# Edge counts: sources as TensorE weights with narrow target windows, and ScalarE sharing the one-hots of the other count

**Trace summary.** One profiled execution on the slowest core, in us unless ns is written; L12 is line 12 of the kernel. 1 busy time (PEld: TensorE's weight loads), 2 busy tenths in 40 slices (PEclk: granted clock), 3 DMA queues, 4 the chain that ended last, 5 costly groups with the idle time before them and its releaser, 6 DMA issues.

```text
span 1302.4 us, 16475 instructions
## 1 busy us (share of the span) xinstructions
PE 1034.0 (79%) x5239; PEld 703.3 (54%) x5239; DVE 689.3 (53%) x1856; ACT 323.8 (25%) x509; POOL 36.8 (3%) x42
## 2 busy tenths in 40 slices
PE   2699799788687999789768657797766469999677
PEld 1477445344333677567555543676535357777455
DVE  6767889777745677740231496313674531111361
ACT  0000000265454344311110033212674112111110
POOL 5000000000000000000000031000000000000100
PEclk9999899899999899979979769898788769999778
DMA  7000000000000000001100000021000001122001
GB/s 251 6 1 1 1 1 0 1 1 0 1 1 0 1 1 1 2 25 57 49 0 1 1 1 1 25 59 46 1 1 1 1 1 57 59 62 64 17 17 36
DMA packets 13758, 27.53 MB, mean 21 GB/s; under 512 B 1540, under 2 KB 3808, under 8 KB 13320
## 3 DMA queue, kind: packets, MB, share of 16 engines
q1 hardware_dynamic: 13704, 26.80, 6.8%
HBM read 26.15 MB, written 0.64 MB: 21 GB/s over the span
## 4 chain that ended last, share of the span: by engine, by line
PE 66%; DVE 23%; ACT 5%; issue 3%; DMA 1%; DVEq 1%; SPq 0%; ACTq 0%
PE PS L1000 12%; PE PS L1026 12%; PE PS L741 8%; PE PS L928 6%; DVE hid_all L1392 3%; PE PS L813 3%; DVE big L1509 2%; PE PS L721 2%; PE PS L1082 2%; PE PS L744 2%; PE PS L715 2%; PE PS L917 2%; PE PS L1198 2%; ACT big L437 1%; PE PS L864 1%
## 5 line engine op out<-in xcount | busy, mean ns | idle before, releaser
L741 PE MATMUL PS<-hid_all 128*125 128x500 bf16 (+1 forms) x544 | 173.5, 399 | 9.8 <-DVE hid_all L1392 9.0
L1000 PE MATMUL PS<-XT,wtile 128*128 128x500 f32 (+1 forms) x576 | 167.8, 435 | 2.6 <-DVE big L1655 1.8
L1026 PE MATMUL PS<-wtile,hid_all 128*125 128x256 f32 x720 | 167.5, 380 | 0.6 <-ACT hid_all L544 0.6
L1392 DVE TENSOR_SCALAR hid_all<-node_iota,id 128x625 bf16<-128x625 f16 (+3 forms) x560 | 151.3, 354 | 31.1 <-PE PS L744 24.7
L1026 PEld LDWEIGHTS PS<-wtile,hid_all 128*125 128x125 f32 x720 | 129.7, 188 | 19.2 <-ACT hid_all L544 0.9
L1000 PEld LDWEIGHTS PS<-XT,wtile 128*128 128x128 f32 x576 | 98.9, 193 | 74.9 <-issue 68.0
L1669 DVE TENSOR_TENSOR hid_all<-hid_all,big 128x625 f32<-128x625 f32 x48 | 39.0, 812 | 162.1 <-ACT hid_all L544 162.1
L744 PE MATMUL PS<-hid_all 128*125 128x125 bf16 (+1 forms) x544 | 121.7, 224 | 0.0
L544 ACT ACTIVATE hid_all<-PS,cols 128x625 f32<-128x625 f32 x72 | 56.3, 784 | 255.0 <-PE PS L1000 188.0
L741 PEld LDWEIGHTS PS<-hid_all 128*125 128x125 bf16 (+1 forms) x544 | 75.9, 140 | 78.9 <-DVE hid_all L1392 45.9
L928 PE MATMUL PS<-big 125*125 125x257 f32 x384 | 108.1, 392 | 0.1
(11 more groups left out here) (378 smaller groups left out, 1323.8 us busy)
## 6 DMA issues: line engine op xcount, KB each, us to landing
wtile<-in_wffn SPq DMA_DIRECT2D x72, 256.0 KB, 2.6
rows<-in_rows SPq DMA_DIRECT2D x1, 1728.5 KB, 16.0
wmat<-in_wmat SPq DMA_DIRECT2D x1, 1483.0 KB, 14.0
rows<-in_rows SPq DMA_DIRECT2D x1, 1300.0 KB, 15.9
X<-in_x SPq DMA_DIRECT2D x1, 625.0 KB
out_x<-X SPq DMA_DIRECT2D x1, 625.0 KB
wout<-in_wout SPq DMA_DIRECT2D x1, 512.0 KB, 17.2
big<-in_idxrow SPq DMA_DIRECT2D x2, 156.2 KB
```

The costliest lines, as they stand in the source:

```text
L741: mm(PS[0:P, m, 0:500], w, onehot[0:rows_, u, 0, 0:500], start=False, stop=False, skip_group_check=True)
L1000: ins = mm(wide(2 * (u % 2))[:, c0:c1, :], wtile[:, u, h * 128:h * 128 + 128], XT[:, h, c0 * P:c1 * P], start=(h == 0), stop=(h == 1 and n ...
L1026: ins = mm(yv(j), src[:, u % 2, j * P:j * P + P], wtile[:, u, 256:512], start=first and j % 2 == 0, stop=False, skip_group_check=True)
L1392: ins = v.tensor_scalar(onehot[0:rows_, u, sd, n0:n1], node_iota[0:rows_, n0:n1], ids[0:rows_, sd, ds(t, 1)], None, ALU.is_equal)
```

**Timings so far.**

| | before |
|---|---|
| median of 3 runs | 1305.9 us (1298.35 to 1309.92) |
| profiled execution: its own time, span | 1304.15 us, 1302.4 us |
| busy: PE, DVE, ACT, POOL | 1034.0, 689.3, 323.8, 36.8 us |
| chain that ended last: PE, DVE, ACT | 66%, 23%, 5% |
| first and last one-hot of the two counts (L1392) start at | 42.7 us, 239.4 us |
| the two copies of counts by ACT (L418) on the chain | 2.25 us at 159.12, 2.24 us at 240.26 |

**Reference program.**

```python
# second list, the graph attention that picks experts (Nc nodes, HEADS = 4, NUM_EXPERTS = 4)
e = leaky_relu(a_src[src] + a_dst[dst], 0.2)
e_max = segment_max(e, dst)
ee = exp(e - e_max[dst])
alpha = ee / (segment_sum(ee, dst)[dst] + 1e-16)
agg = segment_sum(h[src] * alpha[:, :, None], dst) + b_gat
# first list, for example
agg = segment_sum(dinv[src] * dinv[dst] * h[src], dst)
```

**Patch.**

- The second count takes 13 rounds, 104 tiles. Sources are the weights, in all five node tiles, and only a window of targets (`NEAR2`, one for each round) is streamed, so the counts come out as [source, target]; the users of C2 and C2T swap. A target outside its window is sent through the path of leftovers, which has 256 + 104 tiles and runs only if there is one; decoding of the leftovers moves into that path.
- In the first count ACT makes the source one-hot of every fourth tile, as Relu(1 - (id - iota)^2) in two instructions; DVE copies counts of two node tiles out, ACT the other three.
- In the gather PE spreads the id rows of chunk t+2 ahead of the products of chunk t, not behind them. In the edge loop that follows, one small turn comes an iteration later.
- In the attention DVE multiplies the exponentials of all four heads.
- In FFN 1 and 2 the first two up-projections come before the gates are spread.

```diff
-ROUNDS = 15
+ROUNDS = 13
 TOP = 8 * ROUNDS
 
 
-def usual_node_tiles2(r):
-
-    lo = (375, 250, 125, 125)[r // 8] if r < 32 else 0
-    hi = 625 if r < 40 else 500 if r < 64 else 375 if r < 80 else 250 if r < 104 else 125
-    return list(range(lo // P, hi // P))
+NEAR2 = [(400, 625), (324, 616), (244, 592), (168, 556), (64, 500), (12, 468), (0, 412), (0, 372), (0, 324), (0, 280),
+         (0, 220), (0, 176), (0, 120)]
+NREST = NT2 + TOP
...
-            for h in range(2):
-                pool.wait_ge(S["gat_exp"], h + 1)
-                zh = big[0:P, h, :].rearrange("p (j n) -> p j n", j=J)
-                g.tensor_tensor(zh, zh, C2T[:], ALU.mult).then_inc(S["gat_mul_pool"], 1)
...
+            def fourth_onehot(i, u, first):
+
+                s.activation(gap16[:, u, :], node_iota[0:P, :], ACT.Square, scale=-1.0, bias=id1[0:P, 0, ds(4 * i + 3, 1)]
+                             ).then_inc(S["gap_ready"], 1)
+                act.wait_ge(S["gap_ready"], i + 1)
+                if not first:
+                    act.wait_ge(S["onehot_used"], TOP + 4 * i)
+                s.activation(onehot[0:P, 3, 0, 0:N], gap16[:, u, :], ACT.Relu, scale=-1.0, bias=ones_col[0:P, :]
+                             ).then_inc(S["onehot_act"], 1)
+            fourth_onehot(0, 0, True)
+            fourth_onehot(1, 1, False)
+            with act.Fori(1, NT1 // 8) as i:
+                fourth_onehot(2 * i, 0, False)
+                fourth_onehot(2 * i + 1, 1, False)
             act.wait_ge(S["onehot_used"], TOP + NT1)
-            evacuate_counts(C1)
+            s.copy(C1[:, 0:3, 0:500], PS[0:P, 0:3, 0:500])
+            s.copy(C1[:, 0:4, 500:625], PS[0:P, 5, 0:500].rearrange("p (m c) -> p m c", m=4)).then_inc(S["counts_out"], 1)
...
-            def count(t, u, rows_, nodes, ready="onehot_ready", used="onehot_used"):
-
-                pe.wait_ge(S[ready], t + 1)
+            def count(i, u, nodes):
+
+                t = 4 * i + u
+                pe.wait_ge(S["onehot_ready"], TOP + t + 1)
+                if u == 3:
+                    pe.wait_ge(S["onehot_act"], i + 1)
                 for m in nodes:
-                    w = onehot[0:rows_, u, 1, m * P:m * P + P]
-                    mm(PS[0:P, m, 0:500], w, onehot[0:rows_, u, 0, 0:500], start=False, stop=False,
+                    w = onehot[0:P, u, 1, m * P:m * P + P]
+                    mm(PS[0:P, m, 0:500], w, onehot[0:P, u, 0, 0:500], start=False, stop=False,
                        skip_group_check=True)
                     b, c = (5, m * P) if m < 4 else (6, 0)
-                    ins = mm(PS[0:P, b, c:c + P], w, onehot[0:rows_, u, 0, 500:625], start=False, stop=False,
+                    ins = mm(PS[0:P, b, c:c + P], w, onehot[0:P, u, 0, 500:625], start=False, stop=False,
                              skip_group_check=True)
-                ins.then_inc(S[used], 1)
+                ins.then_inc(S["onehot_used"], 1)
...
+            def count2(t, u, near, ready="onehot_ready", used="onehot_used"):
+                pe.wait_ge(S[ready], t + 1)
+                n0, n1 = near
+                for m in range(J):
+                    w = onehot[:, u, 0, m * P:m * P + P]
+                    if n0 < 500:
+                        e = min(n1, 500)
+                        ins = mm(PS[0:P, m, n0:e], w, onehot[:, u, 1, n0:e], start=False, stop=False,
+                                 skip_group_check=True)
+                    if n1 > 500:
+                        o = max(n0, 500)
+                        b, c = (5, m * P) if m < 4 else (6, 0)
+                        ins = mm(PS[0:P, b, c + o - 500:c + n1 - 500], w, onehot[:, u, 1, o:n1], start=False, stop=False,
+                                 skip_group_check=True)
+                ins.then_inc(S[used], 1)
             with pe.If(none_left < 1):
-                with pe.Fori(0, NT2 // 4) as i:
+                with pe.Fori(0, NREST // 4) as i:
                     for u in range(4):
-                        count(4 * i + u, u, 128, range(J), "rest_onehot", "rest_used")
-            with pe.If(even2 > 0):
-                for r in range(0, TOP, 8):
-                    with pe.Fori(r // 4, r // 4 + 2) as i:
-                        for u in range(4):
-                            count(4 * i + u, u, 128, usual_node_tiles2(r))
-            with pe.Else():
-                with pe.Fori(0, TOP // 4) as i:
+                        count2(4 * i + u, u, (0, N), "rest_onehot", "rest_used")
+            for r, near in enumerate(NEAR2):
+                with pe.Fori(2 * r, 2 * r + 2) as i:
                     for u in range(4):
-                        count(4 * i + u, u, 128, range(J))
+                        count2(4 * i + u, u, near)
...
 
                 for u in range(2):
                     t = 2 * i + u
+                    if not (isinstance(i, int) and i == 19):
+                        id_rows(t + 2, u, False)
                     pe.wait_ge(S["ids_onehot"], t + 1)
                     if not (isinstance(t, int) and t < 2):
                         pe.wait_ge(S["gT_sb"], t - 1)
                         ins = mm(PS[:, u, 0:500], tab16[:, sd, j, :],
                                  onehotT[:, u, sd, j, :], start=(n == 0), stop=(n == len(sides) - 1))
                     ins.then_inc(S["gathered"], 1)
-                    if not (isinstance(i, int) and i == 19):
-                        id_rows(t + 2, u, False)
                     if not (isinstance(t, int) and t < 1):
                         turn(t - 1, 1 - u)
 
...
+                if not first:
+                    edge_turn(k - 2, isinstance(k, int) and k == 2)
...
+                elif n < 3:
+
+                    up(0, 0, True)
+                    up(0, 1, True)
+                    gate_rows(n, 4 * n - 4)
...
-                pe.wait_ge(S["gat_mul_pool" if h < 2 else "gat_mul"], h % 2 + 1)
+                pe.wait_ge(S["gat_mul"], h + 1)
...
+            def near_onehots(t, u, near, wait):
+
+                if wait is not None:
+                    dve.wait_ge(S["onehot_used"], wait)
+                n0, n1 = near
+                v.tensor_scalar(onehot[:, u, 0, 0:N], node_iota[:], id2[:, 0, ds(t, 1)], None, ALU.is_equal)
+                v.tensor_scalar(onehot[:, u, 1, n0:n1], node_iota[:, n0:n1], id2[:, 1, ds(t, 1)], None, ALU.is_equal
+                                ).then_inc(S["onehot_ready"], 1)
+
             def ids2_onehots(g0, g1):
 
-                with dve.Fori(g0, g1) as i:
-                    for u in range(4):
-                        onehots(id2, 4 * i + u, u, 128, (0, 1), 4 * i + u - 3)
-            for u in range(4):
-                onehots(id2, u, u, 128, (0, 1), None)
-            ids2_onehots(1, 5)
+                for r in range(g0, g1):
+                    if r == 0:
+                        for u in range(8):
+                            near_onehots(u, u % 4, NEAR2[r], u - 3 if u > 3 else None)
+                    else:
+                        with dve.Fori(2 * r, 2 * r + 2) as i:
+                            for u in range(4):
+                                near_onehots(4 * i + u, u, NEAR2[r], 4 * i + u - 3)
+            ids2_onehots(0, 2)
...
-                        onehots(id1, t0 + u, u, P, (0, 1), t0 + u + TOP - 3, usual_node_tiles(t0 + u))
+                        onehots(id1, t0 + u, u, P, (0, 1) if u < 3 else (1,), t0 + u + TOP - 3, usual_node_tiles(t0 + u))
...
+            dve.wait_ge(S["onehot_used"], TOP + NT1)
+            v.tensor_copy(C1[:, 3:5, 0:500], PS[0:P, 3:5, 0:500])
+            v.tensor_copy(C1[:, 4, 500:625], PS[0:P, 6, 0:125]).then_inc(S["counts_out"], 1)
+            dve.wait_ge(S["counts_out"], 3)
...
-                v.tensor_tensor(z(h), z(h), C2T[:], ALU.mult).then_inc(S["gat_mul"], 1)
+                v.tensor_tensor(z(h), z(h), C2[:], ALU.mult).then_inc(S["gat_mul"], 1)
...
+            gat_mul(0, 5)
...
+            gat_mul(1, 7)
...
```

More of the change, by code:

```diff
@@ L103, in gnn_ffn_program @@
         id2 = sb("id2", [128, 2, TOP])
-        is_usual = sb("is_usual", [1, 3], I32)
-        usual = sb("usual", [128, 3])
+        is_usual = sb("is_usual", [1, 2], I32)
+        usual = sb("usual", [128, 2])
         zero16 = sb("zero16", [128, 128], BF16)
@@ L126, in gnn_ffn_program @@
         bounds2 = big[:, 2, 2200:2200 + 2 * TOP].rearrange("p (a b) -> p a b", a=2)
+        gap16 = big[0:P, 0, 2000:2000 + N].bitcast(BF16).rearrange("p (b n) -> p b n", b=2)
         key = big[:, 3, 0:NT2]
         top = big[:, 3, 300:300 + TOP]
-        rest2 = big[:, 3, 500:500 + 2 * NT2].rearrange("p (a b) -> p a b", a=2)
-        scr2 = big[:, 3, 1100:1100 + 2 * NT2].rearrange("p (a b) -> p a b", a=2)
+        rest2 = big[:, 3, 500:500 + 2 * NREST].rearrange("p (a b) -> p a b", a=2)
+        scr2 = big[:, 3, 1300:1300 + 2 * TOP].rearrange("p (a b) -> p a b", a=2)
+        both2 = big[:, 3, 1600:1600 + 2 * NT2].rearrange("p (a b) -> p a b", a=2)
         hid_all = sb("hid_all", [128, 4, 632])
@@ L529, in gate_rows @@
```

(88 more changed lines are left out.)

39 lines of the change are left out of this document (13 added, 26 removed).

**Estimate beforehand.** The prediction took PE to limit the second count and DVE to be full in the first. Savings of 24 + 3 + 10 + 7 + 6 + 3 = 53 us gave 1253 us, range 1232 to 1274.

**Effect.**

| | before | after |
|---|---|---|
| median | 1305.86 us (1298.35 to 1309.92) | 1246.22 us (1245.0 to 1247.87) |
| profiled execution's span | 1302.4 us | 1243.0 us |
| busy: PE, DVE, ACT, POOL | 1034.0, 689.3, 323.8, 36.8 us | 999.2, 654.3, 387.6, 23.1 us |
| mean granted clock | 0.898 | 0.896 |

The account below looks back on a forecast made before the run.

Parts of the forecast that it names:

- The second count is bound by PE and goes by the columns streamed: Second count: PE is the limit, 162,000 columns stream in place of 220,000, 112 us become 88; 24 us saved.
- Two rounds of extraction fewer: Ahead of the second count, two extraction rounds and the decoding of leftovers fall away; some 3 us of DVE work.
- In the first count DVE is full, ACT at 1.57 us for four tiles comes just below it: First count: full DVE loses 40 of 320 one-hots, ACT becomes a close bound; 9 us, plus 1 for the shared copy.
- In the attention two tiny DVE instructions are held by POOL: Attention: two 125x5 DVE instructions held by POOL become short, DVE gets two multiplications of 3.4 us; 7 us saved.
- In the gather PE is idle for 13 of 90 us, and earlier id rows fill perhaps 6: Gather: of PE's 13 us idle in 90, id rows spread earlier fill perhaps 6 us.
- The first up-projections ahead of the gates, in FFN 1 and 2, and the small turn of the edge loop an iteration later give 3 us together: FFN 1 and 2 and the edge loop: the gates and the late turn save 3 us together.
- The forecast's way to slower: Second count: one target outside its narrower window runs 360 leftover tiles, about 575 us more, 1830 us; chance 3%.

**Why the prediction was right, and which of its terms were not.**

The forecast was 53 us less and 59.6 us were measured, inside the range. Its largest term, the second count, is the largest measured one, though only part of it comes the way that was argued. The second largest, the gather, it had at a third, and one small change that it counted as a gain was a loss. That the sum came out as near as it did is partly luck: these two stood against each other.

The main cause of the outcome is work and waiting taken off PE in two stretches: 26 us in the second edge count, 19 us in the gather behind the two counts. With the old, wider windows alone the kernel took 1261.4 us against 1246.2. With the gather's old order alone it took 1267.8, the median of two executions at 1264 us and two at 1271.

- *The second count is bound by PE and goes by the columns streamed; 24 us.* The size is right, 26.2 us in the trace, the mechanism in part. Widening the windows alone to 210,000 columns from 162,000 made the count 15.5 us longer, where a count that goes by matmuls would have lost 5. But that is 0.32 ns a column, and the five middle windows, 80,000 columns in 34.06 us, cost 0.43: in the rest of the count short matmuls and waits for DVE (8.1 us) set the pace. At 0.32 ns the 58,000 columns between before and after are an estimated 19 us. The other 7 fit the two rounds that fell away, which the forecast priced only by their columns. Before the change they took 13.0 us, with DVE busy in 13.37 of the last 14 us, for 16 pairs of matmuls that are 4.3 us at the 0.27 us a pair of the middle rounds. What these two rounds were worth by themselves was not tried.
- *Two rounds of extraction fewer, 3 us.* The trace shows 4.1 us.
- *In the first count DVE is full, ACT at 1.57 us for four tiles comes just below it; 9 us, and 1 for the shared copy.* The mechanism was right, the size a little large: 7.1 us. ACT takes 1.63 us for four tiles (0.80 and 0.82 us an instruction), 65 us for the count. What the forecast left out is PE, which had been as full as DVE (72.59 of 74 us): in the chain of waits of this stretch DVE falls from 34% to 2%, and now 55% lie on PE and 24% on ACT. With DVE making all the one-hots again the stretch took 79.2 us in place of 74.0 and the kernel 1252.0. The shared copy gave the 1.0 us forecast.
- *In the attention two tiny DVE instructions are held by POOL; 7 us.* Right: 8.3 us, and they went from 6.69 us to 0.17. With POOL multiplying again they took 6.68 and 6.70 us and the kernel 1257.5. The Trainium skill ("SBUF — State Buffer", section "🔬 SBUF: two separate sides") says that a DVE instruction with two inputs in SBUF shares an exclusive lock with a GpSimd instruction that reads SBUF, and that the one that starts later is blocked whole. The trace agrees: DVE's instruction started 0.1 us behind POOL's of 6.77 us and ended with it.
- *In the gather PE is idle for 13 of 90 us, and earlier id rows fill perhaps 6.* This term was mis-sized: 19.2 us. The idle time was taken as the ceiling and half of it as a guess. It was not spread waiting but one ring: cast, one-hots, products, id rows, cast, closed over two chunks, 4.71 us, with no engine full. Spreading the id rows ahead of the products opened it, and then PE alone set the pace at 1.93 us a chunk, 3.9 for two. All of PE's idle time went (13.0 us of waits became 0.4), and PE's busy time for about as many matmuls fell from 76.8 us to 73.0. With the old order alone the gather took 116.7 us, just as before the change.
- *The first up-projections ahead of the gates, in FFN 1 and 2, and the small turn of the edge loop an iteration later give 3 us together.* Here the step failed, in both halves. The edge loop became 11.4 us longer. The turn had stood at the end of the loop's iteration, where PE must wait for ACT's cast of the next input in any case, and had filled that wait; moved between two products, it left PE idle there in ten iterations, mostly for 1.5 to 1.7 us (waits of 15.1 us in the loop in place of 6.6). With only the turn put back the loop took 59.5 us in place of 68.6 and the kernel 1240.6, so the change as made is 5.6 us slower than it need be. Part of the difference goes with the granted clock (0.97 before, 0.88 with the change, 0.92 with the turn put back). The gates gave more than was thought, 7.7 us in their two stretches, but with their old order the kernel lost only 4.5 us, since the stretches behind FFN 2 take 3.6 us more when the gates come late, at a lower granted clock (0.68 and 0.79 against 0.76 and 0.83). Why it is lower stays open.

The forecast's way to slower, a target outside its window, did not come about: the path of leftovers does not show in the trace.

**What to carry to other kernels.**

Idle time of an engine in a pipelined loop is best read along the chain of waits: where the chain goes round several engines and none is full, moving the one instruction that closes the ring can free all of it: here 13.0 us of waits became 0.4. The other way round, a cheap instruction that waits for something may be standing in a gap that exists anyway; before moving it, look at what its engine would wait for next without it. And a sum that hits is no proof of its terms: here a gain 13 us larger than forecast and an unforeseen cost of 11 us stood against each other, and only the table by stretch shows it. Nor is a term that hits proof of its mechanism: the count that was forecast by columns came out to 2 us, and some 7 of its 26 us look like DVE's work at its end.

**What the runs showed of the hardware that was not expected.**

The start of the kernel comes in two lengths. The second count was cleared at 39.5 to 40.1 us in five profiled executions of kernels that begin alike (the change and four variants) and at 45.4 and 45.5 us in the other two (DVE alone making the one-hots, and the gather's old order). Timeline of the last (start us, us, instruction):

```profile
18.80 4.48 POOL L377 MEMSET C2T<- 125x5120 bf16 x1
19.00 0.43 DVE L1379 SCALAR_TENSOR_TENSOR big<-big 128x256 f32<-128x256 f32 x1
19.46 3.96 DVE L1381 TENSOR_SCALAR big<-big 128x256 f32<-128x256 f32 x1
...
23.92 1.25 DVE L1383 TENSOR_SCALAR big<-big 128x256 f32<-128x256 f32 x1
```

In the changed kernel's profile the same L1381 takes 0.29 us and is over at 18.43, before POOL's memset starts at 19.42. Where the memset comes first, it takes 3.96 us and ends just behind the memset, while an instruction with two inputs at 19.00 takes its usual 0.43. L1383, behind it, takes 1.25 us in place of 0.29, beside two more memsets. The Trainium skill ("SBUF — State Buffer", section "Who interferes with whom") says that a DVE instruction with two SBUF inputs contends with a GpSimd instruction that reads SBUF and not with one that only writes it. The trace agrees, with the 0.43 us. The Trainium skill ("SBUF — State Buffer", section "Who interferes with whom") also says that `tensor_scalar` can enter the two-port modes of DVE, which contend with GpSimd, the later one being blocked whole. The trace agrees, with the 3.96 us; that L1381 ran in such a mode the trace does not show.

The four executions of the gather's old order lie at 1263.9, 1264.6, 1271.0 and 1271.1 us, and the profiled one, with the held instruction, is the 1271.1. Such a collision fits the gap, but that is not shown: only that one of the four was profiled, and with DVE alone making the one-hots the profiled execution, with the same long start, took 1254.1 us, only 1.6 to 3.2 more than the other three.
